# Rounded halves of the GELU activations written by ScalarE in some chunks, and weight splits in four wide pieces

**Profile.** One profiled execution on the slowest core, in us unless ns is written; L12 is line 12 of the kernel. 1 busy time (PEld: TensorE's weight loads), 2 busy tenths in 40 slices (PEclk: granted clock), 3 DMA queues, 4 the chain that ended last, 5 costly groups with the idle time before them and its releaser, 6 DMA issues. The chain is left out here.

```text
span 1186.3 us, 24662 instructions
## 1 busy us (share of the span) xinstructions
PE 1136.0 (96%) x8066; PEld 1057.7 (89%) x8067; DVE 777.0 (65%) x1876; ACT 553.6 (47%) x1002; POOL 255.5 (22%) x313
## 2 busy tenths in 40 slices
PE   6999999999999999999999988999899999999995
PEld 5898899988998988998988987999899999999994
DVE  5666466785475776467764679577877667766662
ACT  3442343543343532444532447776676445554542
POOL 3010000110140100231100513236423232323231
PEclk9999999999999999999999999999999999999998
DMA  5001000020010020110100451358675254245338
GB/s 173 1 1 36 1 1 1 2 72 1 17 61 2 1 72 1 39 38 1 36 1 1 140 187 25 59 127 234 192 200 128 50 129 116 57 120 127 55 60 288
DMA packets 70631, 84.65 MB, mean 71 GB/s; under 512 B 11664, under 2 KB 62096, under 8 KB 70544
## 3 DMA queue, kind: packets, MB, share of 16 engines
q1 hardware_dynamic: 57104, 66.22, 17.8%
q0 software_dynamic: 13440, 17.32, 8.0%
HBM read 55.31 MB, written 29.25 MB: 71 GB/s over the span
## 5 line engine op out<-in xcount | busy, mean ns | idle before, releaser
L1716 PE MATMUL ps<-w2s,hs 128*128 128x256 f32 x1728 | 251.6, 280 | 17.3 <-DVE hs L1682 16.5
L1716 PE MATMUL ps<-xt,w1s 128*128 128x256 f32 x1746 | 256.7, 283 | 2.5 <-issue 2.4
L1716 PEld LDWEIGHTS ps<-w2s,hs 128*128 128x128 f32 x1728 | 222.3, 189 | 22.7 <-DVE hs L1682 14.4
L1716 PEld LDWEIGHTS ps<-xt,w1s 128*128 128x128 f32 x1746 | 225.8, 189 | 3.3 <-issue 3.2
L1034 ACT ACTIVATE h<-ps,b1t 128x256 f32<-128x256 f32 x288 | 136.5, 477 | 125.5 <-PE ps L1716 70.9
L773 POOL DMA_INDIRECT acc_rows<-y_w,now_s x72 | 119.0, 1652 | 167.6 <-ACT y_w L1052 106.1
L1680 DVE CAST hs<-h 128x256 fp32r<-128x256 f32 x288 | 88.0, 306 | 95.3 <-ACT h L1034 54.5
L1682 DVE TENSOR_TENSOR hs<-h,hs 128x256 fp32r<-128x256 f32 x288 | 123.6, 429 | 9.9
L1716 PE MATMUL ps<-xs,wh 128*128 128x512 f32 x384 | 121.4, 397 | 1.7 <-issue 1.7
L1716 PEld LDWEIGHTS ps<-vk,pr 128*128 128x128 f32 x768 | 95.9, 190 | 4.7 <-DVE pr L1536 2.5
L1716 PE MATMUL ps<-vk,pr 128*128 128x256 f32 x768 | 97.1, 282 | 1.8 <-DVE pr L1536 1.8
(11 more groups left out here) (248 smaller groups left out, 1721.2 us busy)
## 6 DMA issues: line engine op xcount, KB each, us to landing
w1r<-in_w SPq DMA_DIRECT2D x13, 1024.0 KB
w2r<-in_w SPq DMA_DIRECT2D x13, 1024.0 KB
xg<-sorted_rows SPq DMA_DIRECT2D x38, 272.0 KB
b2t<-in_b SPq DMA_DIRECT2D x37, 128.0 KB
xn<-in_x SPq DMA_DIRECT2D x4, 1024.0 KB, 5.0
acc_rows<-r_out SPq DMA_DIRECT2D x4, 1024.0 KB, 5.0
rows<-acc_rows SPq DMA_DIRECT2D x8, 512.0 KB, 5.3
out_tokens<-cols_out SPq DMA_DIRECT2D x8, 512.0 KB, 5.5
```

The source lines that it names most:

```text
L1716: ins = t.matmul(out, left[l], right[r], start=first and n == 0, stop=last and n == 2, **more)
```

**Starting point.**

| | us |
|---|---|
| time, median of 3 runs (1186.76 to 1188.88) | 1186.88 |
| time of the profiled execution | 1187.99 |
| its span | 1186.3 |
| TensorE busy in the span | 1136.0 |
| VectorE busy | 777.0 |
| ScalarE busy | 553.6 |
| GpSimd busy | 255.5 |
| mean granted TensorE clock | 0.992 |

**Task.**

```python
logits = xf @ gate_w
probs = jax.nn.softmax(logits, axis=-1)
dispatch_w, expert_idx = jax.lax.top_k(probs, TOP_K)
combine = jnp.sum(jax.nn.one_hot(expert_idx, E, dtype=xf.dtype) * dispatch_w[..., None], axis=1)
for e in range(E):
    h = jax.nn.gelu(xf @ w1[e] + b1[e], approximate=False)
    y = h @ w2[e] + b2[e]
    out = out + combine[:, e:e + 1] * y
return x + out.reshape(B, S, D)
```

**Patch.**

- In some chunks ScalarE runs GELU twice over the same PSUM bank: once into `hs[0]` (rounded to fp32r), once into `h32`. VectorE then leaves out its cast and only counts the semaphore. It is so in chunks 2, 5 and 7 of a step that splits weights, in all eight of an unrolled step that doesn't, and in 1, 3, 5 and 7 of a looped step that doesn't.
- ScalarE asks in the unrolled steps 1 to 11 too whether the next step's weights are new, with a branch between two copies of the step's code, and leaves the split out where they are not. VectorE did so already.
- A weight split takes four pieces of 1024 columns instead of eight of 512, at other chunks.
- ScalarE waits for the routing tables (`tab_a`, `tab_b`) earlier.

```diff
-        EARLY = {4: (0, 1), 5: (2, 3), 6: (4, 5), 7: (6, 7)}
-        W_AT = {0: (0,), 1: (1,), 3: (2,), 4: (3,), 5: (4,), 6: (5,), 7: (6, 7)}
+        EARLY = {4: (0,), 5: (1,), 6: (2,), 7: (3,)}
+        PIECES = 4
+        WIDE = KC * FF * 2 // PIECES
+        HI_PIECE_AT = {0: 0, 1: 1, 4: 2, 6: 3}
+        def twice(f, split, unrolled):
+
+            return f in ((2, 5, 7) if split else range(FC) if unrolled else (1, 3, 5, 7))
+
+        W_AT = {0: (0,), 2: (1,), 4: (2,), 6: (3,)}
...
# ScalarE
+                m, q = divmod(f, PIECES // 2)
+                if q == 0:
+                    act.wait_ge((w1_in, w2_in)[m][n], at(u, 16, 16))
                     if not first:
-                        act.wait_ge((h_mm, y_mm)[f // 4], at(s, FC, -FC))
+                        act.wait_ge((h_mm, y_mm)[m], at(s, FC, -FC))
+                c = slice(q * WIDE, (q + 1) * WIDE)
+                hi = (w1s, w2s)[m][n][0][:, :, :].rearrange("p a b -> p (a b)")
+                a.copy(hi[:, c], (w1r, w2r)[m][:, n, c]).then_inc(ws_act, 1)
...
-                    if isinstance(i, int):
+                    if isinstance(i, int) and s == 0:
                         chunks(i, n, True)
                     else:
                         with act.If(fresh_at(s + 1)):
                             chunks(i, n, True)
                         with act.Else():
-                            act.wait_ge(ws_act, at(s, 8, 8))
-                            act.sem_inc(ws_act, 8)
+                            act.wait_ge(ws_act, at(s, PIECES, PIECES))
+                            act.sem_inc(ws_act, PIECES)
                             chunks(i, n, False)
...
+                    if twice(f, split, isinstance(i, int)):
+                        if not (new and n == 0):
+                            act.wait_ge(y_mm, at(i, 2 * FC, gi + 1 - FC))
+                        a.activation(hs[0][:, f, :], bank(gi % 4, STEP), ACT.Gelu,
+                                     bias=b1t[:, n, f:f + 1])
                     a.activation(h32[:, gi % 4, :], bank(gi % 4, STEP), ACT.Gelu,
                                  bias=b1t[:, n, f:f + 1]).then_inc(h_act, 1)
-                    if split:
-                        w_piece(s + 1, 1 - n, (i if n == 0 else i + 1), f)
+                    if split and f in HI_PIECE_AT:
+                        w_piece(s + 1, 1 - n, (i if n == 0 else i + 1), HI_PIECE_AT[f])
...
+            act.wait_ge(tab_a, 1)
             for i in range(LOOP_AT):
+                if i == LOOP_AT - 1:
+                    act.wait_ge(tab_b, 1)
                 steps(i)
-            act.wait_ge(tab_b, 1)
...
# VectorE
-                dve.wait_ge(ws_act, at(s, 8, f + 1))
+                dve.wait_ge(ws_act, at(s, PIECES, f + 1))
+                c = slice(q * WIDE, (q + 1) * WIDE)
...
-                    v.tensor_copy(hs[0][:, f, :], h32[:, gi % 4, :]).then_inc(h_hi, 1)
+                    if twice(f, split, isinstance(i, int)):
+                        dve.sem_inc(h_hi, 1)
+                    else:
+                        v.tensor_copy(hs[0][:, f, :], h32[:, gi % 4, :]).then_inc(h_hi, 1)
...
# TensorE
                 if f == 0:
-                    pe.wait_ge(ws_dve, at(s, 8, 4))
+                    pe.wait_ge(ws_dve, at(s, PIECES, PIECES // 2))
...
-                if f % 2 == 0:
-                    pe.wait_ge(ws_dve, at(s, 8, 5 + f // 2))
+                if f % 4 == 0:
+                    pe.wait_ge(ws_dve, at(s, PIECES, PIECES // 2 + 1 + f // 4))
```

More of the change, by code:

```diff
@@ L547, in load_weights @@
             def load_weights(s, n, u):
-                sp.wait_ge(ws_act, at(s, 8, -8))
+                sp.wait_ge(ws_act, at(s, PIECES, -PIECES))
                 sp.sem_inc(sp_held, 1)
-                sp.wait_ge(ws_dve, at(s, 8, -8))
+                sp.wait_ge(ws_dve, at(s, PIECES, -PIECES))
                 sp.sem_inc(sp_held, 1)
@@ L966, in w_piece @@
                 first = isinstance(s, int) and s < 2
-                if f % 4 == 0:
-                    act.wait_ge((w1_in, w2_in)[f // 4][n], at(u, 16, 16))
+                m, q = divmod(f, PIECES // 2)
+                if q == 0:
+                    act.wait_ge((w1_in, w2_in)[m][n], at(u, 16, 16))
                     if not first:
-                        act.wait_ge((h_mm, y_mm)[f // 4], at(s, FC, -FC))
-                c = slice(f % 4 * 512, (f % 4 + 1) * 512)
-                hi = (w1s, w2s)[f // 4][n][0][:, :, :].rearrange("p a b -> p (a b)")
-                a.copy(hi[:, c], (w1r, w2r)[f // 4][:, n, c]).then_inc(ws_act, 1)
+                        act.wait_ge((h_mm, y_mm)[m], at(s, FC, -FC))
+                c = slice(q * WIDE, (q + 1) * WIDE)
+                hi = (w1s, w2s)[m][n][0][:, :, :].rearrange("p a b -> p (a b)")
+                a.copy(hi[:, c], (w1r, w2r)[m][:, n, c]).then_inc(ws_act, 1)
             for k in range(KC):
@@ L1577, in w_piece @@
             def w_piece(s, n, u, f):
-                dve.wait_ge(ws_act, at(s, 8, f + 1))
-                c = slice(f % 4 * 512, (f % 4 + 1) * 512)
-                hi, lo = [a[:, :, :].rearrange("p a b -> p (a b)") for a in (w1s, w2s)[f // 4][n]]
-                v.tensor_tensor(lo[:, c], (w1r, w2r)[f // 4][:, n, c], hi[:, c].bitcast(F32),
+                m, q = divmod(f, PIECES // 2)
+                dve.wait_ge(ws_act, at(s, PIECES, f + 1))
+                c = slice(q * WIDE, (q + 1) * WIDE)
+                hi, lo = [a[:, :, :].rearrange("p a b -> p (a b)") for a in (w1s, w2s)[m][n]]
+                v.tensor_tensor(lo[:, c], (w1r, w2r)[m][:, n, c], hi[:, c].bitcast(F32),
                                 ALU.subtract).then_inc(ws_dve, 1)
@@ L1666, in steps @@
                         with dve.Else():
-                            dve.wait_ge(ws_dve, at(s, 8, 8))
-                            dve.sem_inc(ws_dve, 8)
+                            dve.wait_ge(ws_dve, at(s, PIECES, PIECES))
+                            dve.sem_inc(ws_dve, PIECES)
                             chunks(i, n, False)
```

**Estimate beforehand.** TensorE was taken to bound the expert stage, losing time to VectorE's queue mostly in unrolled steps; gains of 3.5, 2 and 1.5 us less 1.5 us for ScalarE's branch give 5.5 us off, 1181.4 us, range 1177.0 to 1186.5.

**Effect.** New time over old: 0.9964, so close to no change.

| | before | after |
|---|---|---|
| time, median of 6 runs each, us | 1188.16 | 1183.12 |
| lowest to highest | 1186.76 to 1189.88 | 1182.26 to 1183.86 |
| span of the profiled execution, us | 1186.3 | 1181.8 |

The ratio is 0.9964, 95% interval 0.9952 to 0.9977: the change makes the kernel 5.0 us faster. In a later round the same kernel gave 1182.54 us, ratio 0.9962 (0.9949 to 0.9974).

What follows compares the result with a forecast made beforehand.

Steps and rivals of the forecast that it cites:

- Gross gain of 7.0 us: Whole kernel: casts taken from VectorE give back about 3.5, 2 and 1.5 us, a gain of 7.
- 3.5 us in the first unrolled steps: 700 to 740 us: about 3.5 of TensorE's 6.6 us lost come back, three steps shedding three to eight casts each.
- 1.5 us in the loop: Looped steps: about 1.5 us come back of 5.9 us lost, 5.8 listed as waits for VectorE's low half.
- The middle unrolled steps, 2 us predicted: 785 to 860 us: about 2 us of TensorE's 7.3 us lost come back.
- the 7.3 us: What TensorE loses between 785 and 860 us in the kernel before, part of it not VectorE's.
- The branch, 1.5 us charged: ScalarE branches at 11 more steps, idle 1.6 us each; three chunks ahead hide most, 1.5 us charged.
- The strongest way to a slower kernel: Unrolled steps: branch plus GELU twice delay first low half 1.6 + 0.5 us; 0.8 showing at 11 gives about 1189; slower 0.08.

**Why the prediction was right, and where its terms were not.**

The forecast was 1181.4 us, 5.5 us off, from 7.0 us of gain less 1.5 us for ScalarE's added branch. Measured were 1183.1 and, in a later round, 1182.5 us, 5.0 and 4.4 us less than the kernel before beside it. Direction and size held, and so did the mechanism of the gain. The terms did so only in part, and that the net came out so close is partly luck: a loss of some 3 us was left out, and 1.5 us were charged for something that cost nothing.

**The main cause.** The second GELUs make the kernel faster, by taking 160 of 288 casts out of VectorE's queue. With the weights in eight pieces and ScalarE's branch in both kernels, they took the time from 1187.0 to 1180.0 us, 7.0 us (the two kernels ran on different chips; by their ratios to the kernel before beside each, 0.9991 and 0.9938, it is 6.3 us); with the wide pieces, from 1193.8 to 1183 us, about 11 us. The change as a whole is these 7 us, less some 3 us that the wide pieces cost, and nothing for the branch.

**Gross gain of 7.0 us: right in size, wrong in place.** It was put down as 3.5 us in the first unrolled steps (700 to 740 us), 2 us in the middle ones (785 to 860 us) and 1.5 us in the loop. The transposes that TensorE does once in each step serve as marks in both traces. Between the same marks, steps 0 to 6 gave 4.2 us, steps 6 to 12 lost 2.4 to 2.8, and the looped steps gave 2.8 to 3.3. Of the 4.2 us, 2.1 lie in steps 0 to 3, where 3.5 were expected, and 2.1 in step 5, which already lies at the start of the middle stretch. With narrow pieces the second GELUs gave more in the loop, 5.9 us against the kernel with the branch alone (277.7 to 271.8 us) and 3.7 us against the kernel before (275.5); each is one trace, and such traces differ by some 2 us. How VectorE's queue costs time in the loop shows at the end of a step that splits weights, in the kernel before:

```profile
1063.89 1.28 DVE L1582 TENSOR_TENSOR w2s<-w2r,w2s 128x512 fp32r<-128x512 f32 x2
...
1066.54 0.29 DVE L1680 CAST hs<-h 128x256 fp32r<-128x256 f32 x1 [1.37 <-DVEq L1668]
1066.87 0.43 DVE L1682 TENSOR_TENSOR hs<-h,hs 128x256 fp32r<-128x256 f32 x1
...
1067.53 0.97 PE L1716 MATMUL ps<-w2s,hs 128*128 128x256 f32 x6 [1.19 <-DVE hs L1682]
```

VectorE is late, ends two pieces at 1065.2, is idle 1.37 us behind its own branch, and only then begins on the first chunk of the next step; TensorE, three chunks ahead, has run out and waits 1.19 us. In the changed kernel at the same step:

```profile
1059.88 0.42 DVE L1701 TENSOR_TENSOR hs<-h,hs 128x256 fp32r<-128x256 f32 x1
1060.11 0.47 ACT L1047 ACTIVATE h<-ps,b1t 128x256 f32<-128x256 f32 x1 [1.49 <-ACTq L1030]
...
1061.68 0.29 DVE L1699 CAST hs<-h 128x256 fp32r<-128x256 f32 x1 [1.39 <-ACT h L1047]
...
1062.01 0.76 DVE L1701 TENSOR_TENSOR hs<-h,hs 128x256 fp32r<-128x256 f32 x2
...
1063.17 0.85 PE L1735 MATMUL ps<-w2s,hs 128*128 128x256 f32 x6
```

VectorE reaches its branch at 1060.3, 2.9 us ahead of the product that needs the next low half; in the kernel before it was 1.2 us (1065.2 against 1066.3, when TensorE began to wait). It is idle 1.4 us here too, and the line names a GELU as the releaser, but the step's first GELU, which this cast reads, had ended at 1060.6; so this is again the time behind its branch. The low half is still ready before the product, and TensorE has no gap. The forecast judged the loop by its idle total alone, 5.9 us, and took a quarter of it.

The casts are not all that held up the loop. SyncE's order of transfers, which the next paragraph describes, makes ScalarE late there too, in the kernel before for instance here:

```profile
1052.91 0.47 ACT L1034 ACTIVATE h<-ps,b1t 128x256 f32<-128x256 f32 x1 [3.52 <-DMA b2t<-in_b]
```

With that order changed in the changed kernel, the looped steps took 267.9 instead of 272.2 to 272.7 us, which is 11.65 us a step, where a step that nothing holds up takes 11.62.

**The middle unrolled steps, 2 us predicted: this step failed.** Apart from the 2.1 us in step 5, it won nothing there and lost 2.4 to 2.8 us in steps 6 to 12. In the changed kernel VectorE was not what held these steps up. SyncE issued the next step's biases behind a gather that needs GpSimd's note of the rows, and GpSimd was waiting for its scatter to land; ScalarE stood 10 us and TensorE 6.6 us ahead of step 9. With the biases issued ahead of the gather, the changed kernel took 1175.7 us, 7 less, and TensorE's wait for the low half fell from 18.5 to 7.1 us. Of these 7 us, some 4 came from steps 6 to 12 and the rest from the loop. The forecast allowed that part of the 7.3 us wasn't VectorE's, but took the rest of it as what fewer casts would give back. The releaser in "waits for VectorE's low half" is only the last link: VectorE itself stood 8.8 us waiting for h. SyncE's own waits between 785 and 860 us name the true one, in the changed kernel and, below it, in the kernel before:

```profile
SPq L546 <- POOL now_f L771: 33.1, 5, 9.7
...
SPq L550 <- ACT w2s L973: 16.7, 4, 5.2
SPq L539 <- POOL now_f L764: 7.4, 4, 3.3
```

In the kernel before SyncE is held more by ScalarE's splits, which come first in its order and which ScalarE there makes in every unrolled step; its wait for GpSimd's note is short.

The second GELUs did not make this order costly. The same swap in the kernel before gave 1182.0 us, 5 to 6 less, and the kernel before with ScalarE's branch alone, whose time is that of the kernel before, already has the stop ahead of step 9 (ScalarE 8.0 us, TensorE 4.7 us); so has every trace with ScalarE's branch in which the biases come behind the gather. The trace of the kernel before itself has no such stop and names only 3.0 us as ScalarE's waits for biases between 785 and 860 us, so what the order costs there is measured, but not in which waits. With the swap in both kernels the change is worth 6.3 us (1182.0 to 1175.7); by the marks it wins 4.2 us in steps 0 to 6 and 5.9 in the loop and gives back 2.1 in steps 6 to 12. So the middle steps gain nothing from fewer casts with the biases out of the way either; what bounds them then was not followed up, but TensorE waits there 3.5 us for the gathered rows in the changed kernel, 1.7 us in the kernel before.

**The branch, 1.5 us charged: failed, no cost shows.** The kernel before with that branch alone (and the earlier waits for the tables that come with it) took 1187.0 us, ratio 0.9991 (0.9978 to 1.0004). Behind its branch ScalarE is idle some 1.5 us, as the line at 1060.11 shows, and once 3.7 us, ahead of step 11, but the three chunks that TensorE is ahead are 4.4 us at 11.62 us for a step of eight.

**The wide pieces, counted as nothing: failed, they cost about 3 us.** The forecast had no term for them, and what it charged to the branch by chance paid half of their cost. Four pieces of 1024 columns instead of eight of 512, at other chunks, took the time from 1187.0 to 1193.8 us where VectorE makes all casts, and from 1180.0 to 1182.5 or 1183.1 us with the second GELUs (here the intervals of the ratios overlap at their ends, 0.9922 to 0.9954 against 0.9949 to 0.9974 and 0.9952 to 0.9977, so the 3 us are at the edge of the noise, and only the 6.8 us are clear of it). VectorE's work does shrink: a piece of 1024 takes 1221 ns, two of 512 took 2 x 684 = 1368 ns. But a low half can now stand behind 1.22 us of work for which nobody waits yet. With wide pieces and all casts on VectorE:

```profile
1061.92 1.22 DVE L1598 TENSOR_TENSOR w1s<-w1r,w1s 128x1024 fp32r<-128x1024 f32 x1
...
1063.05 0.68 DVE L1631 TENSOR_TENSOR xt<-ps,xt 128x512 fp32r<-128x512 f32 x1
...
1063.65 0.28 DVE L1699 CAST hs<-h 128x256 fp32r<-128x256 f32 x1
1063.97 0.42 DVE L1701 TENSOR_TENSOR hs<-h,hs 128x256 fp32r<-128x256 f32 x1
...
1064.45 0.97 PE L1735 MATMUL ps<-w2s,hs 128*128 128x256 f32 x6 [0.57 <-DVE hs L1701]
```

TensorE waits 0.57 us in the middle of a step, where the narrow pieces leave no gap. By the marks in the two traces, 2.2 us are lost ahead of step 0, 2.8 in steps 6 to 10 and 2.6 in the loop, and a little is won back elsewhere; the mid-step wait was followed in the loop only. The Trainium skill, "VectorE: DVE Perf Modes", section on the fixed extra latency per instruction, says that a large tile pays the fixed part once and many small ones pay it each; the trace agrees, with 147 ns saved per merged pair. The Trainium skill, "Perfetto Trace Analysis", section "Optimizing Scalar/DVE Operations", adds what bears on this: where these engines aren't saturated but make bubbles on another, breaking instructions up may let work be completed sooner. VectorE is busy 175 of 300 us in the looped steps of the changed kernel, and the narrow pieces are the faster ones. Whether width or placement costs the time wasn't separated; no run changed one without the other.

**The strongest way to a slower kernel**, the branch plus the second GELU delaying the first low half at all 11 unrolled steps, did not come about: steps 0 to 6, with both, are 4.2 us faster.

**What to carry to other kernels.**

A wait that ends with engine X is X's fault only if X was busy during it: follow it back, through the DMA queue's own waits too, until something is reached that was working. Here one line, "TensorE waits for VectorE's low half", held VectorE's full queue, which moving casts to ScalarE cured, and biases issued behind an unrelated wait in SyncE's order, which it couldn't. Issue small transfers that a whole step hangs on ahead of a gather that waits for a slower engine, and measure before merging background work into longer instructions on an engine for whose short operations another one waits.

**What the runs showed that was not expected.**

- The place of two lines in SyncE's program was worth more (7 us after, 5 to 6 before) than the change itself (5).
- A change of which two parts pull apart can look like one small gain: 7 us won and 3 us lost gave 5.0 and 4.4 us.
- In one trace of the kernel before TensorE stopped twice for about 1 us within a single group of six matmuls, between 815 and 819 us, with the DMA engines busy 97% of 810 to 820 us. Neither trace of the changed kernel has it, though one has the DMA engines busy 99% of the same 10 us, and what it was stays open. It belongs to the 16.4 us from the mark in step 7 to that in step 8, so part of what steps 6 to 10 took in the kernel before is this and neither casts nor biases.

```profile
817.10 0.37 PE L1716 MATMUL ps<-xt,w1s 128*128 128x256 f32 x1 [0.93 <-issue]
...
818.51 0.52 PE L1716 MATMUL ps<-xt,w1s 128*128 128x256 f32 x3 [1.04 <-issue]
```
